# Row maxima carried as two more rows of the score contraction, and spare matmuls in the prologue

**Trace summary.** The page is one execution under the profiler, slowest core; times in us unless marked ns, Lnnn a source line. Parts: engine busy times, 40 slices in busy tenths (PEclk is TensorE's granted clock), DMA queues, the critical chain, the costliest instruction groups (busy, mean ns, idle before and its releaser), DMA issues.

```text
span 658.1 us, 7314 instructions
## 1 busy us (share of the span) xinstructions
PE 634.4 (96%) x2660; PEld 335.6 (51%) x2660; DVE 356.7 (54%) x612; ACT 314.8 (48%) x564; POOL 154.5 (23%) x182
## 2 busy tenths in 40 slices
PE   6999999999999999999999998999999989999994
PEld 4543323343333333333333232677877767788884
DVE  3244443435354453544535030688777989576876
ACT  2122344544444444444444445768888777634220
POOL 3134226005004050050300000333444434400000
PEclk9555555555555555555555555999999999999998
DMA  7000000000000000000000000400200000000000
GB/s 251 0 1 0 0 1 1 1 0 1 0 1 0 1 0 1 1 0 1 0 1 0 1 0 1 121 8 0 66 1 0 1 1 1 0 1 1 1 17 16
DMA packets 6718, 8.27 MB, mean 13 GB/s; under 512 B 1557, under 2 KB 5018, under 8 KB 6682
## 3 DMA queue, kind: packets, MB, share of 16 engines
q1 hardware_dynamic: 6264, 7.61, 3.7%
q10 hardware_dynamic: 418, 0.20, 0.1%
HBM read 7.28 MB, written 0.52 MB: 12 GB/s over the span
## 4 chain that ended last, share of the span: by engine, by line
PE 86%; DVE 9%; ACT 2%; issue 2%; DMA 1%; POOLq 0%; POOL 0%; SPq 0%; DVEq 0%; ACTq 0%
PE psum L789 18%; PE psum L777 13%; PE psum L750 10%; PE psum L779 9%; PE psum L701 4%; PE psum L971 4%; PE psum L870 2%; DVE hid L1227 2%; PE psum L956 2%; PE psum L958 2%; PE psum L957 2%; PE psum L871 2%; PE psum L872 2%; PE psum L883 2%; PE psum L884 2%; PE psum L885 2%
## 5 line engine op out<-in xcount | busy, mean ns | idle before, releaser
L1043 DVE TENSOR_REDUCE neg_max<-psum 128x1 f32<-128x1024 f32 x128 | 151.5, 1220 | 170.7 <-PE psum L750 170.7
L594 ACT ACTIVATE probs<-psum 128x512 f32<-128x512 f32 x256 | 139.8, 599 | 183.4 <-PE psum L779 183.4
L789 PE MATMUL psum<-probs,v_strip 128*9 128x512 f32 x512 | 121.3, 1040 | 2.7 <-ACT probs L594 2.7
L750 PE MATMUL psum<-k_st,q_st 32*128 32x512 f32 x256 | 118.3, 763 | 3.9 <-DVE q_st L1033 3.0
L777 PEld LDWEIGHTS psum<-q_st,k_st 32*128 32x128 f32 x256 | 38.7, 283 | 139.6 <-issue 94.4
L777 PE MATMUL psum<-q_st,k_st 32*128 32x512 f32 x256 | 105.9, 790 | 0.7 <-ACT probs L594 0.7
L513 POOL TENSOR_TENSOR hid_lo<-hid,hid_hi 128x512 fp32r<-128x512 f32 (+1 forms) x51 | 66.5, 1305 | 144.1 <-ACT hid_hi L608 144.1
L1227 DVE TENSOR_TENSOR hid<-gelu,psum 128x512 f32<-128x512 f32 (+1 forms) x102 | 69.3, 685 | 34.7 <-ACT gelu L624 30.3
L779 PE MATMUL psum<-m_rows,m_ones 3*128 3x512 bf16 x256 | 87.0, 645 | 0.0
L750 PEld LDWEIGHTS psum<-k_st,q_st 32*128 32x128 f32 x256 | 60.3, 323 | 24.6 <-DVE neg_max L1043 13.2
L608 ACT CAST hid_hi<-hid 128x512 fp32r<-128x512 f32 (+1 forms) x102 | 62.8, 616 | 17.1 <-DVE hid L1227 16.2
(11 more groups left out here) (156 smaller groups left out, 721.4 us busy)
## 6 DMA issues: line engine op xcount, KB each, us to landing
ctx_rows<-in_ctx SPq DMA_DIRECT2D x5, 640.0 KB, 8.7
w_rows<-in_L_ffn_w_weight SPq DMA_DIRECT2D x1, 1024.0 KB, 6.0
x_rows<-in_x SPq DMA_DIRECT2D x2, 256.0 KB, 4.4
out<-x_rows SPq DMA_DIRECT2D x2, 256.0 KB, 2.3
wqkv<-in_L_attn_qkv_w ACTq DMA_DIRECT2D x1, 192.0 KB, 3.4
wproj<-in_L_attn_proj_w SPq DMA_DIRECT2D x1, 64.0 KB, 9.5
bias_p<-in_L_attn_proj_b SPq DMA_DIRECT2D x1, 64.0 KB, 9.7
bias_in<-in_L_attn_qkv_b ACTq DMA_DIRECT2D x1, 1.0 KB, 4.7
```

What stands on the lines that cost most here:

```text
L594: nc.scalar.activation(probs[:, n % 2, hh, :], bank, ACT.Exp, scale=SCALE).then_inc(score_done, 1)
L750: last = mm(slot[:, halves[n]], q_st[rows, g, at:at + P], k_st[rows, g, halves[n]], start=True, stop=True)
L789: last = mm(pv_bank[VW * hh:VW * hh + VS, :], v_strip[:, kb, GH * g + hh, :], probs[:, n % 2, hh, :], start=(kb == 0), stop=(kb == KB - 1))
L1043: V.tensor_reduce(neg_max[:, u, i:i + 1], slot, axis=AX.X, op=ALU.max, negate=True).then_inc(vec_free, 1)
```

**Old kernel.**

| what | before |
|---|---|
| median of three runs | 660.68 us |
| the profiled execution | 659.86 us, span 658.1 us |
| TensorE (PE) busy | 634.4 us (96%) |
| VectorE (DVE) busy | 356.7 us (54%) |
| ScalarE (ACT) busy | 314.8 us (48%) |
| GpSimd (POOL) busy | 154.5 us (23%) |

**Computes.**

```python
qkv = x @ qkv_w + qkv_b                        # x: 1024 x 128, 16 heads of 8
attn = softmax(einsum('bnhd,bmhd->bhnm', q, k) * 8 ** -0.5)
x = layernorm(x + einsum('bhnm,bmhd->bnhd', attn, v).reshape(b, n, c) @ proj_w + proj_b)
h = gelu(x @ ctx.T) * (x @ ctx.T)              # ctx: 6404 x 128
x = layernorm(x + h @ ctx)
# 8 experts: softmax gate, best 2 of 4 groups, then top 2; silu(gate) * up, then down
x = layernorm(x + sum_e combine[:, e] * ((silu(x @ w1[e].T) * (x @ w3[e].T)) @ w2[e].T))
```

**Change tried.** The contraction's strip of 32 rows held four products of parts (high and low of q with high and low of k). Now its first block of 8 rows holds, instead of low by low, the row maxima: two rows in which k is one and q is the negated maximum, in two parts, and six rows of zeros. A score is one matmul. The maxima tiles are made with those two rows of q still zero. Turning the maxima then rewrites a unit's q: the identity times q and the turned parts are summed in a bank, and ScalarE copies the bank over q. The strips of the values become 32 columns wide, of which 9 hold what they held and 23 zeros; a matmul that zeroed the bank of the weighted sums is left out. Matmuls whose result nobody reads are added: seven ahead of the first maxima tile, and two after each of the last five maxima tiles of the prologue. Some tiles change place in memory, and VectorE instead of ScalarE takes the biases from PSUM, adding the ones. Left out here are only the moved allocations.

```diff
@@ -29,12 +29,12 @@
 EPS = 1e-5
 SCALE = float(D) ** -0.5
 
-PARTS = 3
+PARTS = 2
 GH = 4
 NG = H // GH
 ROWS = 4 * D
 VW = 32
-VS = D + 1
+VS = VW
 KB = N // P
 UNITS = 2 * NG
 STEPS = UNITS * KB
@@ -58,6 +58,7 @@
 BUILDS = 4 * NG
 FULLS = 4
 SPLIT_AT = UT + 2
+FIRST_FILL, LATE_FILL = 7, 2
 
 
 PROJ = (56, 9)
...
@@ -421,13 +422,14 @@
             nc.gpsimd.affine_select(out=ident[:, :], in_=ident[:, :], compare_op=ALU.not_equal, fill=1.0, base=0,
                                     pattern=[[-1, P]], channel_multiplier=1).then_inc(ident_made, 1)
             pool.wait_ge(ident_made, 1)
-            nc.gpsimd.tensor_copy(ident_rep[:, :, :, :], ident[:, :].rearrange("p (h d) -> p h d", d=D).unsqueeze(2)
-                                  .broadcast_to([P, H, 4, D])).then_inc(ident_spread, 1)
-            nc.gpsimd.memset(m_pad[:, :, :], 0.0).then_inc(constants_set, 1)
-            nc.gpsimd.memset(m_ones[:, :], 1.0).then_inc(constants_set, 1)
+            nc.gpsimd.memset(ident_rep[:, :, 0, :], 0.0).then_inc(ident_spread, 1)
+            nc.gpsimd.tensor_copy(ident_rep[:, :, 1:4, :], ident[:, :].rearrange("p (h d) -> p h d", d=D).unsqueeze(2)
+                                  .broadcast_to([P, H, 3, D])).then_inc(ident_spread, 1)
+            nc.gpsimd.memset(m_pad[:, :, :].bitcast(f32), 0.0).then_inc(constants_set, 1)
             nc.gpsimd.memset(one_row[:, :], 1.0).then_inc(constants_set, 1)
-            nc.gpsimd.tensor_copy(m_ident[:, :], ident[:, :]).then_inc(constants_set, 1)
-            nc.gpsimd.memset(v_strip[:, :, :, D:VS], 1.0).then_inc(constants_set, 1)
+            nc.gpsimd.tensor_copy(ident_r[:, :], ident[:, :]).then_inc(constants_set, 1)
+            nc.gpsimd.memset(v_strip[:, :, :, D + 1:VS], 0.0).then_inc(constants_set, 1)
+            nc.gpsimd.memset(v_strip[:, :, :, D:D + 1], 1.0).then_inc(constants_set, 1)
             for mask, n in ((lt4, 4), (lt8, NE)):
                 link(nc.gpsimd.memset(mask[:, :, :], 1.0))
                 nc.gpsimd.affine_select(out=mask[:, :, :], in_=mask[:, :, :], compare_op=ALU.is_ge, fill=0.0, base=-1,
@@ -451,12 +453,9 @@
                 if u:
                     pool.wait_ge(score_ready, turned_maxima_tile(u - 1) + 1)
                 whole = neg_max[:, u, :].rearrange("p (b h) -> p b h", h=GH)
-                rest = m_rest[:, :].rearrange("p (b h) -> p b h", h=GH)
                 parts = m_pad[:, :, :].rearrange("p b (h w) -> p b h w", w=VW)
                 link(nc.gpsimd.tensor_copy(parts[:, :, :, 0], whole))
-                link(nc.gpsimd.tensor_tensor(rest, whole, parts[:, :, :, 0], ALU.subtract))
-                link(nc.gpsimd.tensor_copy(parts[:, :, :, 1], rest))
-                nc.gpsimd.tensor_tensor(parts[:, :, :, 2], rest, parts[:, :, :, 1], ALU.subtract).then_inc(m_made, 1)
+                nc.gpsimd.tensor_tensor(parts[:, :, :, 1], whole, parts[:, :, :, 0].bitcast(f32), ALU.subtract).then_inc(m_made, 1)
 
             def split_columns(c):
 
@@ -523,9 +522,7 @@
             nc.scalar.dma_start(bias_v[:, :], qkv_b[2 * C:3 * C].unsqueeze(0)).then_inc(bias_v_here, 16)
             sc.wait_ge(x_turned, 2)
             nc.scalar.copy(x_T[:, halves[1]], psum[:, 1, :]).then_inc(x_T_half[1], 1)
-            sc.wait_ge(bias_spread, 1)
-            nc.scalar.copy(bias_col[:, :, :].rearrange("p g w -> p (g w)"), psum[:, 2, 0:2 * NG]).then_inc(bias_set, 1)
-            sc.wait_ge(bias_set, 1)
+            sc.wait_ge(bias_set, 2)
 
             def tile():
 
@@ -560,7 +557,8 @@
 
             def take_maxima(u):
 
-                nc.scalar.copy(m_rows[:, u % 2, :], tile().bitcast(bf16)[:, 0:HALF]).then_inc(score_done, 1)
+                half, g = divmod(u, NG)
+                nc.scalar.copy(q_st[:, g, halves[half]], tile()).then_inc(score_done, 1)
 
             def take_between(what):
 
@@ -681,14 +679,17 @@
 
             for _ in range(WARM_UP):
                 mm(psum[:, 3, 0:P], ident[:, :], ident[:, :], start=True, stop=True)
-            pe.wait_ge(constants_set, 4)
-            pads = m_pad[:, :, :].rearrange("p b c -> p (b c)")
-            mm(pv_bank, m_pad[:, 0, :], pads, start=True, stop=True)
+            pe.wait_ge(constants_set, 3)
             for th in range(2):
                 pe.wait_ge(x_here[th], 16)
                 for b in range(HB):
                     last = nc.tensor.transpose(psum[:, th, P * b:P * (b + 1)], x_rows[:, HB * th + b, :], ident[:, :])
                 last.then_inc(x_turned, 1)
+
+            def keep_busy(n):
+
+                for _ in range(n):
+                    mm(pv_bank[:, 0:2 * P], ident[:, :], x_T[:, 0:2 * P], start=True, stop=True)
 
             def build(b):
 
@@ -752,10 +753,12 @@
 
             def turn_maxima(u):
 
+                half, g = divmod(u, NG)
+                bank = tile()
+                mm(bank, ident_r[:, :], q_st[:, g, halves[half]], start=True, stop=False)
                 pe.wait_ge(m_made, u + 1)
-                bank = tile().bitcast(bf16)
                 for b in range(HB):
-                    last = nc.tensor.transpose(bank[:, P * b:P * (b + 1)], m_pad[:, b, :], m_ident[:, :])
+                    last = mm(bank[:, P * b:P * (b + 1)], m_pad[:, b, :], ident_r[:, :], start=False, stop=b == HB - 1)
                 last.then_inc(score_ready, 1)
 
             def attend_rows(u):
@@ -774,9 +777,7 @@
                 if kb == 0 and hh == 0:
                     pe.wait_ge(score_done, turned_maxima_tile(u) + 1)
                 bank = tile()
-                mm(bank, k_st[rows, g, P * kb:P * (kb + 1)], q_st[rows, g, halves[half]], start=True, stop=False)
-                top = slice(ROWS * hh, ROWS * hh + PARTS)
-                mm(bank, m_ones[top, :], m_rows[top, u % 2, :], start=False, stop=True).then_inc(score_ready, 1)
+                mm(bank, k_st[rows, g, P * kb:P * (kb + 1)], q_st[rows, g, halves[half]], start=True, stop=True).then_inc(score_ready, 1)
 
             def weighted_sums(n):
 
@@ -813,19 +814,22 @@
 
             build(0)
             pe.wait_ge(bias_here, 16)
-            pe.wait_ge(ident_spread, 1)
+            pe.wait_ge(ident_spread, 2)
             for g in range(NG):
                 last = mm(psum[:, 2, 2 * g:2 * (g + 1)], ident_rep[:, GH * g:GH * (g + 1), :, :].rearrange("p h r d -> p (h r d)"),
                           bias_in[:, :], start=True, stop=True)
             last.then_inc(bias_spread, 1)
             for b in range(1, FIRST_BUILDS):
                 build(b)
-            pe.wait_ge(bias_set, 1)
+            keep_busy(FIRST_FILL)
+            pe.wait_ge(bias_set, 2)
             for t in range(UT + LEAD):
                 if t == SPLIT_AT:
                     turn_maxima(0)
                 max_tile(t)
                 between(between_max_tiles(t))
+                if t >= UT - 1:
+                    keep_busy(LATE_FILL)
 
             for n in range(STEPS):
                 u, kb = divmod(n, KB)
@@ -1013,15 +1017,21 @@
 
             ve.wait_ge(ident_made, 1)
             blocks = ident[:, :].rearrange("p (h r d) -> p h r d", r=4, d=D)
-            link(V.tensor_reduce(low_rows_of[:, 0:1], blocks[:, :, 2:4, :], axis=AX.XYZ, op=ALU.add))
-            V.tensor_reduce(low_rows_of[:, 1:2], blocks[:, :, 1::2, :], axis=AX.XYZ, op=ALU.add).then_inc(rows_marked, 1)
+            link(V.memset(w_rep[:, :, :, 0, :], 0.0))
+            link(V.tensor_reduce(top_rows[:, :], blocks[:, :, 0, 0:PARTS], axis=AX.XY, op=ALU.add))
+            link(V.tensor_reduce(low_rows_of[:, 0:1], blocks[:, :, 3, :], axis=AX.XY, op=ALU.add))
+            V.tensor_reduce(low_rows_of[:, 1:2], blocks[:, :, 2, :], axis=AX.XY, op=ALU.add).then_inc(rows_marked, 1)
             ve.wait_ge(rows_marked, 1)
             ve.wait_ge(wqkv_here, 16)
             for w in (1, 0):
-                cols = wqkv[:, C * w:C * (w + 1)].rearrange("p (h d) -> p h d", d=D).unsqueeze(2).broadcast_to([P, H, 4, D])
-                V.tensor_copy(w_rep[:, w, :, :, :], cols).then_inc(w_spread, 1)
+                cols = wqkv[:, C * w:C * (w + 1)].rearrange("p (h d) -> p h d", d=D).unsqueeze(2).broadcast_to([P, H, 3, D])
+                V.tensor_copy(w_rep[:, w, :, 1:4, :], cols).then_inc(w_spread, 1)
             ve.wait_ge(x_turned, 1)
             V.tensor_copy(x_T[:, halves[0]], psum[:, 0, :]).then_inc(x_T_half[0], 1)
+            ve.wait_ge(bias_spread, 1)
+            sums = psum[:, 2, 0:2 * NG].rearrange("p (g w) -> p g w", w=2)
+            V.tensor_copy(bias_col[:, :, 0], sums[:, :, 0]).then_inc(bias_set, 1)
+            V.tensor_scalar(bias_col[:, :, 1], sums[:, :, 1], top_rows[:, :], None, ALU.add).then_inc(bias_set, 1)
 
             def part_stack(b):
 
```

More of the change, by code:

```diff
@@ L224, in build @@
         x2_T = sb("x2_T", [P, 2, HALF], f32)
+        builds_only = ExitStack()
+        full = sb("full", [P, FULLS, HALF], f32, builds_only)
+        high_v = sb("high_v", [P, HALF], f32r, builds_only)
+        high_p = sb("high_p", [P, HALF], f32r, builds_only)
```

(11 more changed lines are left out.)

**After the run.** Run time went down by 22.6%.

The changed kernel takes 511.37 us (median of four runs, 509.12 to 524.40), against 660.06 us (659.33 to 660.92) for the kernel before in the same session: a ratio of 0.7736, with a 95% interval of 0.7685 to 0.7786.

A forecast was written before the change was run, and what follows sets the result against it. The prediction took TensorE at its lower clock to bound the attention steps. With the clock held, 660.7 - 136 (attention) - 25 (prologue) + 8 (turn, unit changes, fills) is about 508 us, or 490 with better overlap; forecast 498, range 465 to 606.

The forecast's parts named there:

- The 58 us of the removed matmuls: Attention steps: removing 256 matmuls saves two pieces of 0.45 us per step, 64 x 0.90 = 58 us, all on the path.
- The clock at its upper level in the attention: Attention: seven fills close the 3 us gap and wider value strips fill 128 columns, so the clock holds; chance 0.62.
- A step of 2.8 us, set by VectorE and ScalarE: Attention step: row maxima and exponentials, about 2.4 us on either engine, 2.8 with waits; from 4.92, 136 us less.
- 136 less 8 for the turn, unit changes and fills: Attention: 64 x (4.92 - 2.8) = 136 us saved, against 3 us for the maxima's turn and 5 for unit changes and fills.
- 25 us from the prologue: Prologue: its 50 us at the lower clock would nearly halve if the clock holds, giving about 25 us.
- the sum of 508 us: Whole kernel with the clock held: 660.7 - 136 - 25 + 8, about 508 us; better overlap takes it to some 490.
- the time that the prediction gave for a clock that stays low: Whole kernel at the old clock: 660.7 - 58 + 3 = 606 us; fills could add some us.
- The slower case, 670 us,: Whole kernel: clock low, fills cost about 15 us, removed 58 us return as waits for exponentials and banks; slower 0.03.

**Why the prediction was right, with a wrong reason for the clock.**

The main cause: with the second, 3-row matmul of each score gone, TensorE's clock rises from 1.2 to 2.4 GHz in the attention. In all 14 runs of the four kernels without that matmul the time was 504 to 525 us and the mean clock 0.887 to 0.951. With that matmul alone put back into the changed kernel, the clock was up for most of the attention in only two of four runs (547.1 and 551.7 us, the others 666.3 and 666.4); put back into the changed kernel without fills and with narrow strips, in none (608.2, 640.9 and twice 668.3 us, against 512.6 and 525.0 us without it).

- **The 58 us of the removed matmuls.** Predicted from two pieces of 0.45 us a step in the chain of work that ended last. The prediction calls them low-by-low matmuls; the pieces that it priced are the 3-row matmuls that added the row maxima. Right at the lower clock: a step with four context transposes takes 6.10 us in the kernel before and 5.18 without the matmul, 0.92 less, 59 us over 64 steps. At the upper clock the same matmul costs 3.06 - 2.60 = 0.46 us a step, 29 us. By the removal's length alone the time would be about 660 - 59 = 601 us; the other 90 us, 601 to 511, are put down to the clock. The attention by itself agrees: 344 us less 59 would be 285 at the lower clock and was 197, 88 us less.
- **The clock at its upper level in the attention, a chance of 0.62.** Right as to the level (0.96 over 66 to 263 us, from 0.50), wrong as to why. The prediction had seven fills close a gap of 3 us in which the clock was lost, and so hold it, and wider value strips keep it up. In the kernel before the clock was still 1.00 in that gap (10.4 to 13.4 us) and fell at 15.0 us, with TensorE busy again. Nor was it held: with the fills it fell at 22.6 us while TensorE was busy, and ran at 0.50 until 60 us. Without any fill it still came back, at 81 us of the profiled execution, and the kernel took 515.4 us (512.4 to 516.5), within the spread of 509.1 to 524.4 with them. With fills and strips of 9 columns the kernel took 511.4 us (503.6 to 522.4). Neither is needed. The late fills do seem to bring the rise forward: in all three profiled kernels that have them it came 2 to 3 us after the first of them, at 60 to 65 us, and with neither fills nor the second matmul at 81 us (wide strips) and 125 us (narrow). Without the second matmul that is worth no more than the spread of the runs; with it back it may count for more (547 to 666 us with fills and wide strips, 608 to 668 us with neither), but no run takes the fills alone out there. The step of the reasoning that failed is the choice of what governs the clock: the removal was priced by its length only, and with the removed matmul back the clock was up early in only two of eight runs, against 14 of 14 without it.
- **A step of 2.8 us, set by VectorE and ScalarE.** Measured 2.60 us late in the attention, but set by TensorE and VectorE in turn: of two steps, 5.20 us, the chain has 2.77 us of TensorE and 2.37 us of VectorE (two row maxima), and nothing of ScalarE. Over the whole attention a step took 344 / 64 = 5.38 us before and 197 / 64 = 3.08 after, so both step times of the sum, 4.92 and 2.8, were too short, and by luck their difference was nearly right. The whole attention gave 147 us, where the sum had 136 less 8 for the turn, unit changes and fills.
- **25 us from the prologue.** Wrong: it went from 68 to 66 us, because it still ran at 0.50 from 23 to 60 us. This miss and the attention's surplus nearly cancel, which is why the sum of 508 us came so close to 511.4. That is luck, and the range of 465 to 606 us also reaches the time that the prediction gave for a clock that stays low, so a time inside it says little about the mechanism.
- **The slower case, 670 us,** the clock low and the 58 us returned as waits. Without the second matmul no run showed it. With it back two runs took 668 us, the clock low, but there the 58 us had never been removed.

The Trainium skill, "TensorE: Matmul & The Clock Gate", Part 1 (The HAM clock gate), describes a monitor that sets the clock by how busy TensorE has recently been, with throttled as the default. The trace agrees that there is a lower and an upper level (0.50 and 1.00). It doesn't show that being busy, as the profile counts it, is enough: in the kernel before TensorE was busy for all of 100 to 200 us at 0.50. What of TensorE's work the clock does answer to stays open. A second matmul of 128 rows instead of 3 let the clock rise at 84 us and lost it again at 138 us, with TensorE busy throughout (776.1 us; 731.2 in another run).

**What to carry to other kernels.**

Read the granted clock beside the busy share, stage by stage: a stage in which TensorE is busy all the time at 0.50 may have more to win from the clock than from any single matmul (here 90 us against 59). A light matmul that is only there to add a few rows is a candidate to be folded into the contraction of its neighbour, since it costs its own time and may decide the clock too. Before crediting fills or padding for a clock that rose, take each back alone, in several runs, because the same kernel can come out either way (here 547 us and 666 us).

**What the runs showed of the hardware that was not expected.**

- Whether the clock rises can differ from run to run: one program, the kernel before, took 606.8 to 661.3 us in 14 runs, its mean clock 0.691 to 0.783. With the 3-row matmul put back into the changed kernel, four runs gave 547 us, 552 us and twice 666 us.
- The clock fell with TensorE busy without a pause: at 22.6 us of the changed kernel, in a stretch of 128-column matmuls half of which have one row, and at 138 us of the kernel with 128-row second matmuls.
- Seven fills in a gap only put off the fall: in the profiled executions of three kernels with them it came at 22.6, 16.8 and 16.7 us, of five without them at 12.7 to 15.4 us.
